# Reordering the five instruction queues of a two-pass Mamba-2 layer kernel

### Which function is being tuned?

```python
zxbcdt = xn @ in_proj_w.T                  # 1024 -> 2048 z | 2048 x | 64 B | 64 C | 16 dt
def branch(zxbcdt):                        # once forward, once on the reversed sequence
    dt = softplus(dt + dt_bias); A = -exp(A_log)
    xBC = silu(causal_conv(xBC, 4 taps))
    for t in tokens:                       # 16 heads of 128, state 64
        h = h * exp(dt[t] * A) + dt[t] * x[t] B[t]
        y[t] = h C[t]
    y = (y + D * x) * silu(z)
    return y * rsqrt(mean(y * y) + eps) * norm_w
s = (branch_fw + reversed(branch_bw)) @ out_proj_w.T
g = silu(quantized(xn) @ quantized(weight).T + bias)   # MX blocks of 32, 6-bit grid
out = u + s * g
```

### What was edited?

Nothing is computed otherwise, and no buffer is added; steps of the five programs stand at other places. All five lists are permuted in the prologue and in both loops. At the turn the second pass's taps are made by six separate steps, each waiting only for the convolutions that still read its piece, instead of one step that waits for the last of them; SyncE's loads for the second pass are queued in the last group ahead of the last `y_store`; `wo_load` moves into the first group of the second pass, and the 16 scalings of `wo` on DVE and ACT move from ahead of that group's first steps to places among and behind them. The rest of the diff is of the same kind.

```diff
@@ -704,32 +704,34 @@ tensor_program, first pass
         if n:
             z(k + 1, 3)
             w(k, 0)
+        if not last:
+            dt(p)
+        if n and not last:
+            x(p, 0)
+        if n:
             w(k, 1)
-        if not last:
-            dt(p)
-        if n and not last:
-            x(p, 0)
+        if n and not last:
             x(p, 1)
+            x(p, 2)
         w(k + 1, 0)
-        if n and not last:
-            x(p, 2)
         w(k + 1, 1)
+        if last:
+            part_banks()
         if n and not last:
             x(p, 3)
         y(k, 0)
         s(k, 0)
+        if n and not last:
+            x(p, 4)
         if not last:
             cum(p)
-        if n and not last:
-            x(p, 4)
+        h(k)
         y(k, 1)
         s(k, 1)
-        h(k)
...
@@ -1129,51 +1125,57 @@ scalar_program, second pass
     for g in range(NG):
         n, k, p = NG + g, NC + 2 * g, NG + g + 1
         ci = 2 * g
         last = g == NG - 1
-        if g == 0:
-            wo(1)
         ex(k, 0)
-        if g == 0:
-            wo(3)
-            wo(5)
-            wo(7)
-            wo(9)
-            wo(11)
-            wo(13)
-            wo(15)
         ex(k, 1)
         ex(k + 1, 0)
         ex(k + 1, 1)
+        if not last:
+            conv(p, 0)
         if g:
             f(ci - 1, 1)
         if not last:
-            conv(p, 0)
+            conv(p, 1)
+        if g == 0:
+            wo(1)
         square(k, 0)
-        if not last:
-            conv(p, 1)
+        square(k, 1)
+        if g == 0:
+            wo(3)
+        if not last:
+            conv(p, 2)
+        if g == 0:
+            wo(5)
+        if not last:
             cb(p)
-        square(k, 1)
-        f(ci, 0)
-        if not last:
-            conv(p, 2)
         square(k + 1, 0)
         square(k + 1, 1)
+        if g == 0:
+            wo(7)
+        f(ci, 0)
         if not last:
             conv(p, 3)
+        if g == 0:
+            wo(9)
         f(ci, 1)
+        if g == 0:
+            wo(11)
+            wo(13)
         if not last:
             conv(p, 4)
         f(ci + 1, 0)
+        if g == 0:
+            wo(15)
     f(NC - 1, 1)
...
@@ -1181,17 +1183,16 @@ vector_program
-    def conv_weights(back):
+    def conv_weights(back, j):
 
         dve.wait_ge(V.landed("d_ii"))
         dve.wait_ge(V.landed("d_cw", 1 if back else 2))
         if not back:
-            dve.wait_ge(V.conv_mm(NG - 1, 4))
-        for j in range(6):
-            sl = slice(j * 12, (j + 1) * 12)
-            e.tensor_tensor(M.cd[:, sl, :], M.ii[:].unsqueeze(1).broadcast_to([128, 12, 64]),
-                            M.cwt[:, sl].unsqueeze(2).broadcast_to([128, 12, 64]),
-                            op=ALU.mult).then_inc(S["cd_out"], 1)
+            dve.wait_ge(V.conv_mm(NG - 1, min(4, (3 * j + 2) // 4 + 1)))
+        sl = slice(j * 12, (j + 1) * 12)
+        e.tensor_tensor(M.cd[:, sl, :], M.ii[:].unsqueeze(1).broadcast_to([128, 12, 64]),
+                        M.cwt[:, sl].unsqueeze(2).broadcast_to([128, 12, 64]),
+                        op=ALU.mult).then_inc(S["cd_out"], 1)
 
     def skip_diagonals(back):
         dve.wait_ge(V.landed("d_i128"))
...
     for n in range(NG):
         k, p = 2 * n, n + 1
         last = p == NG
-        if n:
-            y(k - 1)
         if not last:
             dt_in(p)
         if n < NG - 2:
             bn(2 * n + 5, 0)
+            bn(2 * n + 5, 1)
+        if n:
+            y(k - 1)
         if not last:
             biased(p)
+        em(k, 0)
         if n < NG - 2:
             xn(2 * n + 4)
-        em(k, 0)
+        ed(k, 0)
         em(k, 1)
-        if n < NG - 2:
-            bn(2 * n + 5, 1)
-        ed(k, 0)
-        em(k + 1, 0)
         if not last:
             steps(p)
         ed(k, 1)
         gate(k, 0)
+        em(k + 1, 0)
+        if not last:
+            sums_in(p)
+        h(k)
+        gate(k, 1)
+        ed(k + 1, 0)
+        if not last:
+            differences(p)
         em(k + 1, 1)
-        ed(k + 1, 0)
...
+        if last:
+            conv_weights(False, 0)
+        guess(k + 1, 2)
+        if not last:
+            lt(p)
         y(k)
...
+        guess(k + 1, 3)
+        if last:
+            conv_weights(False, 1)
+        h(k + 1)
...
-            de(2 * p)
+        if last:
+            conv_weights(False, 2)
...
+        if last:
+            conv_weights(False, 3)
+        if not last:
+            de(2 * p + 1)
+        if last:
+            conv_weights(False, 4)
+            conv_weights(False, 5)
+            de(NC)
+            cf(NC)
...
@@ -1479,189 +1480,208 @@ vector_program, second pass
-        if g == 0:
-            wo(0)
-            wo(2)
-            wo(4)
-            wo(6)
         em(k, 0)
-        if g == 0:
-            wo(8)
-            wo(10)
-            wo(12)
+        em(k, 1)
         ed(k, 0)
-        em(k, 1)
-        if g == 0:
-            wo(14)
         ed(k, 1)
...
@@ -2206,184 +2222,206 @@ sync_program
+        if last:
+            xl(0)
         if n:
             z_store(k + 1)
...
+        if last:
+            x_load(NG, 0)
+            x_load(NG, 1)
...
+        if last:
+            bc_load(NG)
+            kept(NG)
...
+        if last:
+            x_load(NG, 2)
+            mask_load()
...
+        if last:
+            ffn_load()
...
+        if n == 2:
+            taps_load()
+        if last:
+            z_load(NC)
+        if not last:
+            rows(p)
...
+        if last:
+            conv_bias_load()
...
         if last:
-            skip_load()
-        y_store(k)
-        if not last:
-            rows(p)
+            spread(NG)
...
-        if last:
-            conv_bias_load()
+        y_store(k)
         if n and not last:
             xm(p, 2)
         if last:
-            kept(NG)
+            bias_load()
+            x_load(NG, 3)
+            z_load(NC + 1)
+            rows(NG)
+            x_load(NG + 1, 0)
+            bt(NG)
+        if n and not last:
+            xm(p, 3)
+        if last:
+            kept(NG + 1)
+            x_load(NG + 1, 1)
+            xm(NG, 0)
         if not last:
             z_store(2 * p)
-        if n and not last:
-            xm(p, 3)
-        if last:
-            taps_load()
-            bc_load(NG)
-            xl(0)
-            x_load(NG, 0)
-            z_load(NC)
-            x_load(NG, 1)
+        if last:
+            x_load(NG + 1, 2)
+            xm(NG, 1)
             y_store(NC - 1)
-            x_load(NG, 2)
-            mask_load()
-            wo_load(0)
-            x_load(NG, 3)
-            rows(NG)
-            z_load(NC + 1)
-            spread(NG)
-            ffn_load()
-            bt(NG)
-            bias_load()
-            xl(1)
-            xm(NG, 0)
-            wo_load(1)
-            xm(NG, 1)
-            wo_load(2)
+        if n == 2:
+            skip_load()
+        if last:
+            x_load(NG + 1, 3)
             xm(NG, 2)
             xm(NG, 3)
-            y_load(NC)
-            y_load(NC + 1)
-            wo_load(3)
-            bc_load(NG + 1)
-            x_load(NG + 1, 0)
-            xl(2)
-            x_load(NG + 1, 1)
-            x_load(NG + 1, 2)
-            xl(3)
-            ub(0)
-            kept(NG + 1)
-            ub(1)
-            x_load(NG + 1, 3)
     for g in range(NG):
         n, k, p = NG + g, NC + 2 * g, NG + g + 1
         ci = 2 * g
         last = g == NG - 1
-        if not last:
+        if g == 0:
+            wo_load(0)
+            y_load(NC)
+            ub(0)
+        if not last:
+            bt(p)
+        if g == 0:
+            wo_load(1)
+            y_load(NC + 1)
+        if not last:
+            xm(p, 0)
+        if g == 0:
+            wo_load(2)
+        if not last:
+            xm(p, 1)
             spread(p)
-            bt(p)
-            xm(p, 0)
+        if g == 0:
+            wo_load(3)
...
+        if g == 0:
+            xl(2)
...
+        if g == 0:
+            xl(3)
...
```

More of the change, by code:

```diff
@@ L645, in tensor_program @@
     x(0, 1)
+    xt_turn(2)
     x(0, 2)
-    xt_turn(2)
+    cum(0)
+    xt_turn(3)
     x(0, 3)
-    xt_turn(3)
     x(1, 0)
-    cum(0)
+    x(1, 1)
+    x(1, 2)
     x(0, 4)
     x(0, 5)
-    x(1, 1)
     x(0, 6)
     x(0, 7)
-    x(1, 2)
-    x(0, 8)
     x(1, 3)
     x(1, 4)
+    xd_turn(0)
+    conv(0, 0)
+    x(0, 8)
     x(1, 5)
     x(1, 6)
+    conv(0, 1)
     x(1, 7)
+    z(0, 0)
+    z(0, 1)
     x(1, 8)
-    conv(0, 0)
-    xd_turn(0)
-    z(0, 0)
+    conv(0, 2)
+    z(0, 2)
+    bt_turn()
     second_slot()
-    bt_turn()
+    xm_turn(0)
     cb(0)
[L671 to L674, removed]
+    conv(0, 3)
     xm_turn(1)
-    conv(0, 3)
-    z(0, 2)
+    z(0, 3)
     xm_turn(2)
     conv(0, 4)
-    z(0, 3)
+    z(1, 0)
     xm_turn(3)
+    xd_turn(1)
     conv(1, 0)
-    xd_turn(1)
-    z(1, 0)
+    conv(1, 1)
     z(1, 1)
-    conv(1, 1)
+    cb(1)
     xd_turn(2)
-    cb(1)
+    conv(1, 2)
     z(1, 2)
```

(314 more changed lines are left out.)

146 lines of the change are left out of this document (63 added, 83 removed).

### Where does the old version spend its time?

How to read it: one execution, slowest core, us unless ns; L and a number is a source line. 1 busy time by engine, 2 the same in 40 slices (tenths; PEclk the granted TensorE clock), 3 DMA queues, 4 the chain that set the end, 5 groups by cost and what they waited for, 6 DMA issues and landing times.

```text
span 1501.9 us, 39827 instructions; the slowest of 8 cores (1488.1 to 1501.9 us)
## 1 busy us (share of the span) xinstructions
PE 1278.5 (85%) x13474; PEld 799.3 (53%) x13474; DVE 1059.3 (71%) x1579; ACT 829.2 (55%) x1626; POOL 744.1 (50%) x949
## 2 busy tenths in 40 slices
PE   2977888988898889999998237999999999999997
PEld 1744665666566656677665124444454444544443
DVE  2538889888888897888885337666676666666662
ACT  1465556655665566666666255555555555555541
POOL 3435557555655465455552114555555555555543
PEclk9996999989999999999998569999999999999999
DMA  9973668897889777977975698999999999999973
GB/s 182 157 182 91 160 170 191 190 174 185 191 190 191 175 185 175 191 180 174 200 182 123 174 264 189 221 238 232 230 228 236 230 233 229 226 244 220 238 177 99
DMA packets 433009, 290.87 MB, mean 194 GB/s; under 512 B 307039, under 2 KB 377439, under 8 KB 432298
## 3 DMA queue, kind: packets, MB, share of 16 engines
q1 hardware_dynamic: 426122, 275.44, 78.0%
q0 software_dynamic: 6688, 12.88, 6.0%
HBM read 150.19 MB, written 84.94 MB: 157 GB/s over the span
## 4 chain that ended last, share of the span: by engine, by line
PE 51%; DVE 18%; issue 14%; DMA 7%; ACT 3%; POOL 3%; SPq 2%; DVEq 1%; POOLq 0%; ACTq 0%
PE ps L613 13%; PE ps L455 10%; PE ps L599 8%; PE ps L498 6%; PE ps L551 4%; PE ps L568 3%; DVE qs L1428 2%; POOL xd L1735 2%; DMA yz<-u 2%; PE ps L531 2%; SPq L1932 2%; PE ps L467 2%; DVE bns L1218 1%; PE ps L586 1%; DVE e L1356 1%
## 5 line engine op out<-in xcount | busy, mean ns | idle before, releaser
L909 ACT ACTIVATE cvx<-ps,cbt 128x256 bf16<-128x256 f32 x512 | 200.5, 477 | 143.0 <-PE ps L498 111.1
L1775 POOL TENSOR_TENSOR stmp<-st,dec 128x1024 f32<-128x1024 bf16 x62 | 123.4, 1990 | 274.5 <-DVE st L1385 264.1
L455 PE MATMUL ps<-xt,ar 128*128 128x256 bf16 x2048 | 259.2, 286 | 0.0
L613 PE MATMUL ps<-ar 128*128 128x512 bf16 x1024 | 240.5, 381 | 14.7 <-DVE ar L1465 12.5
L467 PE MATMUL ps<-ar,xt 128*128 128x512 bf16 x1024 | 236.9, 382 | 4.2 <-ACT sz L924 2.3
L1376 DVE TENSOR_TENSOR yz<-ps,sz 128x1024 bf16<-128x1024 f32 x128 | 154.8, 1220 | 105.6 <-PE ps L568 105.1
L455 PEld LDWEIGHTS ps<-xt,ar 128*128 128x128 bf16 x2048 | 207.8, 103 | 32.8
L976 ACT ACTIVATE sq<-yz 128x1024 bf16<-128x1024 bf16 x128 | 135.5, 1059 | 161.5 <-DVE yz L1376 160.1
L1789 POOL TENSOR_SCALAR rr<-rr 128x1 f32<-128x1 f32 x192 | 78.2, 407 | 197.0 <-DVE rr L1402 177.3
L613 PEld LDWEIGHTS ps<-ar 128*128 128x128 bf16 x1024 | 96.2, 98 | 125.6 <-issue 20.3
L498 PE MATMUL ps<-stg,cd 64*64 64x256 bf16 x4000 | 137.5, 277 | 29.4 <-ACT cvx L909 22.8
(11 more groups left out here) (140 smaller groups left out, 2045.8 us busy)
## 6 DMA issues: line engine op xcount, KB each, us to landing
u<-u SPq DMA_DIRECT2D x52, 512.0 KB, 5.3
g<-dl SPq DMA_DIRECT2D x64, 256.0 KB, 7.3
sp_z<-sz SPq DMA_DIRECT2D x32, 512.0 KB, 5.6
sp_y<-yz SPq DMA_DIRECT2D x32, 512.0 KB, 3.4
sz<-sp_z SPq DMA_DIRECT2D x32, 512.0 KB, 5.5
sp_x<-stg SPq DMA_DIRECT2D x61, 256.0 KB, 3.0
stg<-sp_x SPq DMA_DIRECT2D x60, 259.0 KB, 5.9
out<-u SPq DMA_DIRECT2D x22, 512.0 KB, 4.0
```

The costliest lines, as they stand in the source:

```text
L455: t = e.matmul(slot[:, b * G:(b + 1) * G], M.wx[j - 1][:, k, b * 128:(b + 1) * 128], xt[:, k, :], start=k == 0, stop=k == 7)
L613: t = e.matmul(slot, M.yt[ci % 2][:, k, :], M.wo[:, k, nh * 512:(nh + 1) * 512], start=k == 0, stop=k == 15)
L909: e.activation(dst[:, j, :], slot[:, at:at + G], AF.Silu, bias=M.cbt[:, t0 + j:t0 + j + 1]).then_inc(S["conv_out"], 1)
L1775: e.tensor_tensor(M.stmp[:].rearrange("p (a q) -> p a q", a=8), M.st[k % 2][:].rearrange("p (a q) -> p a q", a=8), M.dec[k % 2][:].unsquee ...
```

### How long did it take before?

| | |
|---|---|
| median of runs | 1509.73 us |
| profiled execution, its own time | 1503.47 us |
| its span, slowest core | 1501.9 us (cores 1488.1 to 1501.9) |
| granted TensorE clock, mean of the cores | 0.924 to 0.929 |
| busy share PE, DVE, ACT, POOL | 85%, 71%, 55%, 50% |
| HBM traffic | 157 GB/s over the span |

### What was expected?

TensorE was taken to set the pace in both passes, standing still at the turn between them. 1510 - 27 (turn) - 9 (first pass), with zero for prologue and second pass, gave 1474 us, range 1445 to 1502.

### Faster or slower?

The kernel now needs 6.6% less time.

The kernel after takes 1413.16 us (median), the kernel before 1509.56 us in the same runs: ratio 0.934, 95% interval 0.9278 to 0.9402. The profiled execution took 1405.11 us; its cores span 1386.9 to 1403.6 us, at granted clocks of 0.958 to 0.964. One run of the kernel after was slow (1508.28 us): it counts in the median and not in the ratio, and the other four average 1409.3 us.

A forecast was written before the change was run, and what follows sets the result against it.

The forecast's parts named there:

- the one that gave the two loops 9 us and zero: Step on the two passes: some 9 us gained in the first pass, nothing countable in the second.
- nothing I can count, zero: Prologue and second pass: no gain that could be counted, put at zero.
- 9 us forecast: First pass: TensorE's wait for each group's first finished decay tile shrinks 0.5 to 1 us of 3.6, some 9 us.
- 27 us forecast: Turn between the passes: half of 55 idle microseconds gained, 17 for SyncE's wait and about 10 for the output weights.
- SyncE's wait for the last y: Turn: SyncE, held 17.5 us by the backward scan's last y store, delays second-pass loads; queuing them ahead gains 17 us.
- 10, for the output weights: Turn: taking output-weight loads and scaling out of the way of the first decays gains about 10 us.
- The rival: Second pass's first groups and all thirty groups: new collisions and waits give back the turn's gain, 1512 us; within 2%: 0.36.
- left at zero in the forecast: Prologue: no gain that could be counted, put at zero.

### Why was the prediction wrong?

The forecast was 1474 us (1445 to 1502); the kernel took 1413.16. The direction was right, the size was not, and the step that failed is the one that gave the two loops 9 us and zero.

**Main cause.** The new orders cut short waits of TensorE that came back in the groups of both passes, and its granted clock rose as they went; the turn between the passes, the only place where I had looked for much, gave less than a third. Of 98.3 us between the profiled spans, 27.8 lie in 13 groups of the first pass, 30.1 in the second, 29.4 in the turn, 14.6 in the prologue, and 3.6 were given back in the tail.

**The second pass: "nothing I can count, zero" was wrong by 30 us.** One step of one list is enough for it. TensorE computed three decay products in a row with two PSUM slots, so the third waited 2.2 us in each group for an exponential that stands behind a table load of 1.28 us (30.3 us in 14 groups). With only the leftover gate product moved ahead of that third product, the kernel took 1476.48 us against 1506.30 (ratio 0.9813), and 14 groups took 492.3 us instead of 523.2; the whole change makes them 494.4 (494.5, 523.5 and 493.2 by the means of the eight cores). With the second pass's old orders put back into the finished kernel it took 1445.30 us (ratio to the kernel before 0.9592 instead of 0.934), and again 523.1 us for the 14 groups. The wait was there to be read in the trace before; I took a pass in which TensorE is 92% busy (481 of 523 us) for full.

**A wait costs more than its length.** In one group of the trace before: after 2.16 us of waiting, eight gate products took 3.14 us; without the wait they take 1.89. The granted clock in the 4.3 us after the wait was 0.62, so part of them ran at the 1.2 GHz level. With the one step moved, that wait fell by 22.8 us in 14 groups, and the same 4916 matmuls were busy for 467.0 us instead of 481.3, at a granted clock of 1.00 instead of 0.96: 0.6 us less of busy time for each microsecond less of that wait. I had counted waits as idle time only. In the first pass, with the lists of three engines changed, 12 of the 19 us gained were busy time (557.6 us for 6241 matmuls, against 569.5 for 6242), so the ratio is no constant.

**The first pass: 9 us forecast, 27.8 measured, and by another way.** I credited VectorE's list with an earlier first decay tile, and charged the next chunk's two statistics steps against it, though both stood ahead of that tile's second step in the old list too. The wait for that tile did fall, from 45.9 to 21.7 us in 13 groups, but VectorE's list alone made the kernel slower, 1538.90 us (ratio 1.0219), and TensorE's wait for it rose to 65.9 us: VectorE then waited 42.7 us for a state product that TensorE's old list makes later, and 24.5 us for ScalarE. With the lists of TensorE, VectorE and ScalarE together in that pass the kernel took 1483.73 us (ratio 0.9832), and the 13 groups 604.1 us instead of 623.6. With them VectorE's own wait at its gates fell, from 50.4 us before to 14.1 (15.7 with the whole change), as the state is now made and summed while the gate's input is computed; that this is what lets the decay tile come earlier is read from the lists and not shown by a run of its own. GpSimd's and SyncE's lists bring another 5 to 9 us by the means of the eight cores; which step of theirs does it was not tried.

**The turn: 27 us forecast, 29.4 measured (26.9 by the means of the eight cores); the sum held by luck, as its parts did not.** TensorE in the kernel before, the first convolution, the first decay product and the first product of the scan (start, length, idle before it):

```profile
842.78 1.07 PE L498 MATMUL ps<-sbc,cd 64*64 64x256 bf16 x16 [14.50 <-DVE cd L1192]
...
874.51 1.89 PE L531 MATMUL ps<-rh,lts 128*128 128x256 bf16 x8
...
893.92 1.04 PE L551 MATMUL ps<-xtm,e 128*128 128x128 bf16 x8
```

and in the kernel after:

```profile
797.54 1.07 PE L498 MATMUL ps<-sbc,cd 64*64 64x256 bf16 x16 [11.24 <-POOL sbc L1721]
...
817.12 1.89 PE L531 MATMUL ps<-rh,lts 128*128 128x256 bf16 x8
...
823.82 1.01 PE L551 MATMUL ps<-xtm,e 128*128 128x128 bf16 x8 [0.91 <-DVE e L1357]
```

I gave 17 us to SyncE's wait for the last y. That wait went, but the first convolution came only 3.2 us nearer to the end of the scan (14.5 to 11.3 us). TensorE now waits there for GpSimd's zeroing of the halo at 797.1 us, and the six pieces of the taps were no early ones: VectorE made them at 789.3 to 795.9 us, behind the last gates, so by these times the wait would have been little shorter without the zeroing. 12.1 us came later, between that convolution and the first decay product (31.7 to 19.6 us), because transposes no longer stand behind loads in SyncE's queue (TensorE's wait behind them fell from 16.8 us to 1.9), and 12.7 us between the decay product and the first product of the scan (19.4 to 6.7 us). For these last I had said 10, for the output weights. But their scalings moved alone gave nothing (1510.42 against 1506.56 us): TensorE then waited 10.2 us for a small load queued behind the weights. With SyncE's order around the turn added, the turn took 111.3 us (110.2 with the whole change, 139.7 before), with the taps still in one step; the kernel took 1487.73 us against 1506.20. SyncE's order was not run without the moved scalings, so what these add to it stays open.

**The rival was weak.** It said that the output weights' loads and scalings, moved into the first groups of the second pass, and new waits of one microsecond in thirty groups give back what the turn wins, for 1512 us (27 won and 30 lost would make 1513). The first group of that pass cost 2.8 us more (34.9 us between first and third scaling of y against 32.1, means of the eight cores), and the groups behind it got shorter.

**Open.** The prologue's 14.6 us were left at zero in the forecast. They belong to the new lists of the prologue and the first group: they stay (134.0 and 134.2 us to the third dt product, means of the eight cores, against 146.9 before and 132.5 with the whole change) when the groups of either pass get their old orders back. Which step does it was not tried. The trace shows TensorE's wait for the first normalized tokens fall from 27.0 to 14.6 us:

```profile
PE ps L409 <- DVE xn L1232: 27.0, 3, 10.9
```

```profile
PE ps L409 <- DVE xn L1233: 14.6, 2, 10.6
```

**Two pages that bear on it.** The Trainium skill, page "PSUM — Partial Sum Buffer", section "Engine vs sequencer instructions", says that the queues of ScalarE, VectorE and GpSimd are strictly first in, first out, and that matmuls start in program order. The traces agree: nothing passed the decay product that waited 2.16 us, though the gate product behind it could run, as it did at once when it stood ahead. The page "ScalarE: Activation LUTs" of the Trainium skill, section "What ACT_TABLE_LOAD costs", gives about 1283 ns for a table load and a drain of about 1380 ns besides. The trace has the 1.28 us, but no drain in this place: the load starts at 1068.70, and the exponential at 1069.99. The measurement decides, and the wait is explained by the load and the first exponential (1.02 us), without a drain.

### What carries over to other kernels?

In a loop, add up one short wait over all its turns before you look at the long ones that come once: 2.2 us in each group, with the slower products behind them, were worth as much as all that was gained between the passes, and putting an independent product between two that share a ring of two PSUM slots took them away. Price a wait of TensorE with the slower products behind it, here 0.6 us for each microsecond in the second pass. Orders of several queues are one change, not five: one engine's new list alone lost 2.2%, with two more it won 1.7%, and the scalings moved off the path gained nothing alone and 1.1% together with a new order of the loads, which was not tried by itself.

### What was not expected of the hardware?

In the kernel before, TensorE waited only 2.16 us between stretches of full work, and the granted clock was 0.62 over the next 4.3 us (TensorE busy throughout); the group before shows 0.63 over 4.0 us behind the same wait. With these waits cut to at most 0.3 us, 14 groups ran at 1.00. In the kernel after two slices of 20 us with TensorE 7.70 and 7.16 us busy had 0.52 and 0.50, and the slice behind them 0.79.
